# The next batch's key and value products made one step earlier on TensorE, in an attention and expert kernel

## The chip, the cores and the metric

The kernel runs on one core of a Trainium2 chip. Time is device time of one execution in microseconds (us); the figure compared is the median over runs. The kernel before takes 921.34 us (median of 3, 919.35 to 921.98). For a kernel of this length about 0.3%, some 2.8 us, can be told from no change.

## The reference

For 16 batches of 256 rows of width 256 there is a cross attention of 16 heads against 77 context rows, with a residual, and then a mixture of 8 experts of which each row takes the two best, with a residual again. The key and value products of the change are `kh` and `vh`:

```python
qh = proj(q, w_q, b_q); kh = proj(k, w_k, b_k); vh = proj(v, w_v, b_v)
scores = jnp.einsum('bhqd,bhkd->bhqk', qh, kh) / jnp.sqrt(jnp.float32(D_K))
attn = jax.nn.softmax(scores, axis=-1)
ctx = jnp.einsum('bhqk,bhkd->bhqd', attn, vh)
...
x = x + _L0_xattn_ref(_layernorm(x, axis=-1), ctx_1024, ctx_1024, ...)
x = x + _L0_ffn_ref(_layernorm(x, axis=-1), router_w, gate_w, up_w, down_w)
```

## The kernel before

Each engine has its own program, written out by hand in a fixed order; semaphores alone tie the engines together. The first part, some 340 us, is attention and routing, a pipeline over batches; the rest is the experts, tile by tile of 128 routed rows.

Every product is made of float16 halves: a number is held as a high part and a low part, and a product is three matmuls (lines 564 to 566).

A pass of the pipeline is called a round here, numbered by its newest batch n; round 10 is the one that makes the keys and values of batch 10. One round works on six batches at once, each a stage further: n (keys and values), a (queries, first scores), b (softmax), c (output product), r (layer norm and router), z (scatter into the experts' regions in DRAM). The rounds 6 to 15 run in a hardware loop of two rounds a turn, the others are unrolled. The rounds 0 to 15 have an n; the two after them have none.

A round has eight steps u, one for each unit of four heads and 128 rows of batch b. In step u TensorE does, in this order: the scores of the unit two ahead (`score`, into bank 0 or 1), the weighing of values of the unit two back (`weigh_values`, 12 small matmuls), `take_high` of the unit one back (line 640, which subtracts the high half so that the low half is left), `turn_probs` of unit u (line 633), and then whatever the table `extra` lists for that step: turned rows, query products, output products, the router, and `project_k` with `project_v`. Those two write bank 5 and wait for the context's low half (`cx_lo_ready`, from GpSimd's line 1590), for the queries' low half of the batch before (`q_lo_ready`, VectorE's line 1154) and for the keys and values before (`kv_full`).

Around a unit the work goes: scores, VectorE's maximum (line 1162) and subtraction (line 1168), ScalarE's exponential (line 872), `turn_probs`, ScalarE's high half (line 878), `take_high`, ScalarE's low half (line 905, units 0 to 6) or VectorE's (line 1173, unit 7), `weigh_values`. A score waits for the subtraction of the unit two before it, since that frees its bank. In its program ScalarE has, for step u, the low half of unit u - 1, the exponential of unit u + 1, the high half of unit u; each must be done before the next begins.

GpSimd scatters the routed rows with four indirect DMAs a round (line 1642), the last of them near the end of the round. The new keys go from bank 5 through VectorE (lines 1134 and 1142), GpSimd (line 1597) and eight DMAs of SyncE (line 363) into the block form that the scores of batch n read in step 6 of the following round.

Of the kernel before, what the change touches and what calls it, by code (L numbers as in the profile page):

```python
# [91 lines left out]
def build(nc, x, ctx_t, w_q, b_q, w_k, b_k, w_v, b_v, w_o, b_o, router_w, gate_w, up_w, down_w, out):  # L92
# [4 lines left out]
    with ExitStack() as stack:  # L97
# [258 lines left out]
        def rows_at(j):  # L356

            return j.plus % 2 + (2 if j.reg is None and j.plus >= B - 2 else 0)
# [25 lines left out]
        def is_first(j):  # L384

            return bool(j) and j.reg is None and j.plus == 0
# [9 lines left out]
        def unit(c, b, a, u):  # L396


            at, v = (c, u + UNITS) if u < 0 else (b, u) if u < UNITS else (a, u - UNITS)
            return (at, v) if at else None  # L400
# [159 lines left out]
        def _(pe):  # L560
# [52 lines left out]
            def score(i, par, u):  # L613
                t, v = divmod(u, UNITS // NT)
                m, half = divmod(v, 2)
                if u == 0:

                    after(pe, q_lo_ready, i.value(KC, KC))
                    after(pe, kd_ready, i.value(SPREAD, SPREAD))

                after(pe, shifted, i.value(UNITS, u - 1))
                keys = [k_diag[:, par, l, m, half * HG:(half + 1) * HG, :].rearrange("p h k -> p (h k)") for l in range(2)]
                three(ps_score[u % 2][:, 0:HG * KS],
                      lambda c: q_hi[:, par, m, t * P:(t + 1) * P], lambda c: q_lo[:, par, m, t * P:(t + 1) * P],
                      lambda c: keys[0], lambda c: keys[1], 1).then_inc(s_made, 1)

            def turn_probs(i, u):

                after(pe, exp_ready, i.value(UNITS, u + 1))
                low_done(pe, i, u - 2)  # L630
                for h in range(HG):

                    mm = pe.matmul(ps_probs[u % 2][0:KS, h * P:(h + 1) * P], probs[:, u % 2, h, :], ident[:], is_transpose=True,  # L633
                                   start=h == 0, stop=h == HG - 1)
                mm.then_inc(p_turned, 1)

            def take_high(i, u):

                after(pe, pt_hi_ready, i.value(UNITS, u + 1))
                pe.matmul(ps_probs[u % 2][0:KS, :], minus16[0:KS, 0:KS], pt_hi[:, u % 2, :],  # L640
                          start=False, stop=True, skip_group_check=True).then_inc(p_rest, 1)

            def weigh_values(i, par, u):
                t, v = divmod(u, UNITS // NT)
                if u == 0:

                    after(pe, v_part, i.value(2, 2))
                if v == 0:

                    after(pe, att_ready, i.value(NT, t))  # L650

                low_done(pe, i, u)
                for g in range(HG):
                    h = v * HG + g
                    mm = three(ps_att[:, h * VW:(h + 1) * VW],
                               lambda c: pt_hi[:, u % 2, g * P:(g + 1) * P], lambda c: pt_lo[:, u % 2, g * P:(g + 1) * P],
                               lambda c: v_parts[:, par, 0, h, :], lambda c: v_parts[:, par, 1, h, :], 1)
                mm.then_inc(pv_made, 1)
# [22 lines left out]
            def turn_x2(r, par):  # L681

                after(pe, row_ready, r.value(2, 2))
                after(pe, slots_ready, r.value(1))
                parts = rows[:, par, :, 0:D].bitcast(F16)
                for c in range(KC):
                    for l in range(2):
                        for t in range(NT):
                            mm = pe.transpose(ps_x2t[:, c, l, t * P:(t + 1) * P],
                                              parts[:, t, l * D + c * P:l * D + (c + 1) * P], ident16[:])  # L690
                mm.then_inc(x2_turned, 1)
# [23 lines left out]
            def body(n, a, b, c, r, z):  # L715
                extra = {0: [(z, ranks)],
                         1: [(not is_first(a) and a, turn_x), (c, turn_att)],
                         2: [(a, project_q)],
                         3: [(c, project_o)],
                         4: [(r, lambda r: turn_x2(r, rows_at(r)))],  # L720
                         5: [(r, router)],
                         7: [(n, project_k), (is_first(n) and n, turn_x), (n, project_v)]}
                for u in range(UNITS):
                    if at := unit(c, b, a, u + 2):
                        score(at[0], at[0].plus % 2, at[1])
                    if at := unit(c, b, a, u - 2):
                        weigh_values(at[0], at[0].plus % 2, at[1])
                    if (at := unit(c, b, a, u - 1)) and at[1] in LOW_ON_ACT:
                        take_high(*at)
                    if b:  # L730
                        turn_probs(b, u)
                    for at, stage in extra.get(u, []):
                        if at:
                            stage(at)
# [72 lines left out]

            counts = []
            batches(pe, body, last_rounds)

            counts += [tile_count(pe, e) for e in range(E // 2, E)]
# [906 lines left out]
```

## Time and profile before

| | |
|---|---|
| median of the runs | 921.34 us |
| the profiled execution | 920.03 us |
| its span | 918.1 us |
| TensorE matmuls busy | 854.1 us, 93% of the span |
| VectorE busy | 601.9 us, 66% |
| ScalarE busy | 478.9 us, 52% |
| GpSimd busy | 298.5 us, 33% |
| mean granted clock of TensorE | 0.971 |

Matmuls overlap, and their ends are modelled, so the 93% says little about how near TensorE is to its peak. In a row of the timeline stand the start, the time of one, the engine, the line, the operation, what it writes from what, and in brackets how long the engine was idle before it and who ended that. PE is TensorE, DVE VectorE, ACT ScalarE, POOL GpSimd, SP SyncE.

### The profile page before, as it was taken

The page shows a single profiled execution, that of the slowest core. Times are in us where ns is not written, and L with a number is a line of the kernel's source. Part 1 is how long each engine was busy: PE and PEld are TensorE (multiplying, and loading weights), DVE is VectorE, ACT ScalarE, POOL GpSimd, SP SyncE. Part 2 cuts the span into 40 slices and gives each one's busy share as a digit, 9 for nine tenths or more (in the row PEclk, how much of TensorE's full clock was granted, in tenths as well). Part 3 has the DMA queues.
Part 4 walks back from the last instruction along what each step waited for, and adds up shares of the span by engine and source line. Part 5 has one row for each costly group of instructions (what it writes and reads, how often), then busy time and mean ns, then how long its engine had stood idle before and what let it go on. Part 6 is the DMA issues. An engine that isn't in the chain of part 4 may idle for free.

```text
span 918.1 us, 31885 instructions
## 1 busy us (share of the span) xinstructions
PE 854.1 (93%) x11936; PEld 777.5 (85%) x11936; DVE 601.9 (66%) x1932; ACT 478.9 (52%) x900; POOL 298.5 (33%) x427
## 2 busy tenths in 40 slices
PE   5898898989998889799999999999999999999995
PEld 3777777777777778688999999999999999999995
DVE  7779787888788776467466447546655647544542
ACT  5778677777777776345244325334434425332331
POOL 4789343343444425342221122222112222221112
PEclk8999998999999979899999999999999999999998
DMA  6211322222223253496256236324624732223221
GB/s 219 77 46 47 97 80 65 65 66 79 67 65 94 79 158 90 102 197 162 35 95 138 35 59 140 68 29 100 127 35 78 154 59 33 31 30 36 35 35 18
DMA packets 109875, 74.03 MB, mean 81 GB/s; under 512 B 66444, under 2 KB 99802, under 8 KB 109818
## 3 DMA queue, kind: packets, MB, share of 16 engines
q1 hardware_dynamic: 83898, 36.09, 16.0%
q0 software_dynamic: 13536, 19.85, 12.1%
q10 hardware_dynamic: 12384, 17.35, 7.4%
q8 instruction: 34, 0.56, 0.3%
q14 instruction: 23, 0.19, 0.1%
HBM read 36.27 MB, written 26.80 MB: 69 GB/s over the span
## 4 chain that ended last, share of the span: by engine, by line
PE 58%; issue 3%; DVE 2%; DMA 2%; ACT 1%; POOL 1%; SPq 0%; ACTq 0%; DVEq 0%; POOLq 0%
PE bank L564 13%; PE bank L566 13%; PE bank L565 13%; PE bank L759 6%; PE bank L760 6%; PE bank L761 6%; DMA raw_tail<-expert_rows 1%; PE bank L640 1%; PE bank L633 1%; DVE e_lo L1296 0%; DVE h_full L1432 0%; ACT h_hi L947 0%; DMA expert_rows<-rows,slot_u 0%; DVE h_lo L1438 0%; ACT pt_hi L878 0%
## 5 line engine op out<-in xcount | busy, mean ns | idle before, releaser
L564 PE MATMUL bank<-xg,e_hi 128*128 128x128 f16 x2176 | 374.8, 220 | 4.2 <-DVE xg L1407 2.3
L566 PE MATMUL bank<-xg,e_lo 128*128 128x128 f16 x2176 | 374.9, 220 | 2.1 <-issue 2.1
L565 PE MATMUL bank<-xg,e_hi 128*128 128x128 f16 x2176 | 374.8, 220 | 1.1 <-issue 1.1
L1665 POOL DMA_INDIRECT out<-y_sb,tok_row x67 | 108.2, 1615 | 425.7 <-DVE y_sb L1427 404.1
L564 PEld LDWEIGHTS bank<-xg,e_hi 128*128 128x128 f16 x2176 | 214.0, 98 | 7.6 <-DVE xg L1407 3.3
L566 PEld LDWEIGHTS bank<-xg,e_lo 128*128 128x128 f16 x2176 | 214.1, 98 | 2.3 <-issue 2.3
L565 PEld LDWEIGHTS bank<-xg,e_hi 128*128 128x128 f16 x2176 | 214.0, 98 | 2.2 <-issue 0.8
L942 ACT ACTIVATE g_act<-bank 128x512 f32<-128x512 f32 x136 | 81.1, 597 | 223.0 <-PE bank L566 207.2
L1432 DVE SCALAR_TENSOR_TENSOR h_full<-bank,g_act 128x512 f32<-128x512 f32 x136 | 94.0, 691 | 121.2 <-ACT g_act L942 117.0
L759 PE MATMUL bank<-e_hi,h_hi 128*128 128x256 f16 x544 | 148.8, 274 | 3.0 <-DVE h_lo L1438 2.4
L760 PE MATMUL bank<-e_lo,h_hi 128*128 128x256 f16 x544 | 148.6, 273 | 0.1
L761 PE MATMUL bank<-e_hi,h_lo 128*128 128x256 f16 x544 | 148.6, 273 | 0.0
L947 ACT ACTIVATE h_hi<-h_full 128x512 f16<-128x512 f32 x136 | 85.6, 630 | 105.8 <-DVE h_full L1432 105.8
L1438 DVE TENSOR_TENSOR h_lo<-h_full,h_hi 128x512 f16<-128x512 f32 x136 | 94.4, 694 | 50.4 <-ACT h_hi L947 46.6
L905 ACT ACTIVATE pt_lo<-bank 77x512 f16<-77x512 f32 x112 | 66.1, 591 | 49.5 <-PE bank L640 46.7
L633 PE MATMUL bank<-ident,probs 128*77 128x128 f32 x512 | 83.3, 288 | 0.0
L1642 POOL DMA_INDIRECT expert_rows<-rows,slot_u x64 | 63.6, 993 | 45.5 <-DMA expert_rows<-rows,slot_u 22.0
L633 PEld LDWEIGHTS bank<-ident,probs 128*77 128x77 f32 x512 | 69.5, 157 | 7.3 <-issue 1.7
L878 ACT ACTIVATE pt_hi<-bank 77x512 f16<-77x512 f32 x128 | 74.2, 579 | 2.8 <-PE bank L633 2.0
L872 ACT ACTIVATE probs<-probs 128x308 f32<-128x308 f32 x128 | 58.0, 453 | 28.1 <-DVE probs L1168 25.8
L1168 DVE TENSOR_TENSOR probs<-bank,row_max 128x308 f32<-128x308 f32 x128 | 60.3, 471 | 3.1 <-PE bank L633 2.6
L1162 DVE TENSOR_REDUCE row_max<-bank 128x4 f32<-128x308 f32 x128 | 59.8, 467 | 2.5 <-issue 1.6
(184 smaller groups left out, 1678.8 us busy)
## 6 DMA issues: line engine op xcount, KB each, us to landing
e_stage<-in_gate_w ACTq DMA_DIRECT2D x24, 256.0 KB
e_stage<-in_up_w ACTq DMA_DIRECT2D x22, 256.0 KB
e_stage<-in_down_w ACTq DMA_DIRECT2D x20, 256.0 KB
expert_rows<-pads SPq DMA_DIRECT2D x8, 530.0 KB
xin<-in_x SPq DMA_DIRECT2D x16, 256.0 KB, 2.8
xres<-in_x SPq DMA_DIRECT2D x16, 256.0 KB
out<-x SPq DMA_DIRECT2D x16, 256.0 KB
k_diag<-k_parts SPq DMA_DIRECT2D x124, 9.6 KB
```

The costliest lines, as they stand in the source:

```text
L564: pe.matmul(dst, a_hi(c), b_hi(c), start=c == 0, stop=False)
L565: pe.matmul(dst, a_hi(c), b_lo(c), start=False, stop=False)
L566: mm = pe.matmul(dst, a_lo(c), b_hi(c), start=False, stop=ends and c == chunks - 1)
L633: mm = pe.matmul(ps_probs[u % 2][0:KS, h * P:(h + 1) * P], probs[:, u % 2, h, :], ident[:], is_transpose=True, start=h == 0, stop=h == HG - 1)
L759: pe.matmul(ps_y[:, 0:D], h_hi[:, f, :], e_hi[:, parity, at:at + D], start=f == 0, stop=False)
L760: pe.matmul(ps_y[:, 0:D], h_hi[:, f, :], e_lo[:, parity, at:at + D], start=False, stop=False)
L761: mm = pe.matmul(ps_y[:, 0:D], h_lo[:, f, :], e_hi[:, parity, at:at + D], start=False, stop=f == FC - 1)
L942: act.activation(g_act[:, s, :], ps_gate[s][:], ACT.Silu, scale=1.0 / WS).then_inc(silu_ready, 1)
L947: act.activation(h_hi[:, s * FS:(s + 1) * FS, :].rearrange("p f t -> p (f t)"), h_full[:, s, :], ACT.Copy).then_inc(h_hi_ready, 1)
L1432: dve.scalar_tensor_tensor(h_full[:, s, :], ps_up[s][:], H_DOWN, g_act[:, s, :], ALU.mult, ALU.mult).then_inc(h_ready, 1)
L1438: dve.tensor_tensor(h_lo[:, s * FS:(s + 1) * FS, :].rearrange("p f t -> p (f t)"), h_full[:, s, :], h_hi[:, s * FS:(s + 1) * FS, :].rearra ...
L1665: pool.indirect_dma_start(out, bass.IndirectOffsetOnAxis(tok_from[:], 0), y_from[:], None, compute_op=ALU.add).then_inc(added, 16)
```

## The change

One entry of TensorE's table moves from step 7 to step 6. The instructions are the same; other engines' programs are unchanged.

```diff
@@ -719,7 +719,7 @@
                          3: [(c, project_o)],
                          4: [(r, lambda r: turn_x2(r, rows_at(r)))],
                          5: [(r, router)],
-                         7: [(n, project_k), (is_first(n) and n, turn_x), (n, project_v)]}
+                         6: [(n, project_k), (is_first(n) and n, turn_x), (n, project_v)]}
                 for u in range(UNITS):
                     if at := unit(c, b, a, u + 2):
                         score(at[0], at[0].plus % 2, at[1])
```

On TensorE, in a round of the loop, from `turn_probs` of unit 6 (bank 2) to the first score of the next round (bank 0), the program before reads as follows. The rows on `cx_hi` into bank 5 are the keys, those of 77x256 the values, the rows on `k_diag` scores, those on `v_parts` weighed values.

```order
L633 MATMUL bank2<-ident,probs 77x128 [waits lo_by_act,exp_ready]
...
L564 MATMUL bank1<-k_diag,q_hi 128x308 [waits shifted]
...
L564 MATMUL bank4<-v_parts,pt_hi 128x17 [waits lo_by_act]
...
L640 MATMUL bank2<-pt_hi,minus16 77x512 [waits pt_hi_ready]
L633 MATMUL bank3<-ident,probs 77x128 [waits lo_by_act,exp_ready]
...
L564 MATMUL bank5<-cx_hi,w_hi 128x77 [waits kv_full,q_lo_ready,cx_lo_ready]
...
L564 MATMUL bank5<-w_hi,cx_hi 77x256
...
L564 MATMUL bank0<-k_diag,q_hi 128x308 [waits shifted]
```

And the same stretch of TensorE in the changed program:

```order
L633 MATMUL bank2<-ident,probs 77x128 [waits lo_by_act,exp_ready]
...
L564 MATMUL bank5<-cx_hi,w_hi 128x77 [waits kv_full,q_lo_ready,cx_lo_ready]
...
L564 MATMUL bank5<-w_hi,cx_hi 77x256
...
L564 MATMUL bank1<-k_diag,q_hi 128x308 [waits shifted]
...
L564 MATMUL bank4<-v_parts,pt_hi 128x17 [waits lo_by_act]
...
L640 MATMUL bank2<-pt_hi,minus16 77x512 [waits pt_hi_ready]
L633 MATMUL bank3<-ident,probs 77x128 [waits lo_by_act,exp_ready]
...
L564 MATMUL bank0<-k_diag,q_hi 128x308 [waits shifted]
```

The 18 matmuls of keys and values have moved ahead of a score, twelve weighing matmuls, `take_high` of unit 6 and `turn_probs` of unit 7. In round 1, where there is no batch b yet, TensorE has only scores beside them, and the move looks so:

```order
 L566 MATMUL bank0<-k_diag,q_lo 128x308
-L564 MATMUL bank1<-k_diag,q_hi 128x308
-L565 MATMUL bank1<-k_diag,q_hi 128x308
-L566 MATMUL bank1<-k_diag,q_lo 128x308
 L564 MATMUL bank5<-cx_hi,w_hi 128x77 [waits kv_full,q_lo_ready,cx_lo_ready]
...
 L566 MATMUL bank5<-w_hi,cx_lo 77x256
+L564 MATMUL bank1<-k_diag,q_hi 128x308
+L565 MATMUL bank1<-k_diag,q_hi 128x308
+L566 MATMUL bank1<-k_diag,q_lo 128x308
 L564 MATMUL bank0<-k_diag,q_hi 128x308 [waits shifted]
```

Here the second score of batch 0 goes behind the keys and values of batch 1. In round 0 nothing else stands in steps 6 and 7.

## Rows read from the trace of the kernel before

**Rows 1.** Waits from 85 to 320 us: who waited for whom, us, times, longest.
```profile
ACT pt_lo L905 <- PE bank L640: 32.0, 37, 2.6
PE bank L564 <- DVE probs L1168: 7.8, 14, 0.8
PE bank L640 <- issue: 2.6, 7, 0.4
PE bank L640 <- ACT pt_hi L878: 1.5, 5, 0.4
```
**Rows 2.** Timeline of PE, ACT, DVE, POOL at the end of round 10.
```profile
197.48 0.29 PE L564 MATMUL bank<-k_diag,q_hi 128*128 128x308 f16 x1
198.71 0.41 PE L640 MATMUL bank<-pt_hi,minus 77*77 77x512 f16 x1 [0.36 <-issue]
199.00 0.97 POOL L1642 DMA_INDIRECT expert_rows<-rows,slot_u  x1 [0.30 <-issue]
199.40 0.20 PE L564 MATMUL bank<-cx_hi,w_hi 128*128 128x77 f16 x1
200.49 0.29 PE L564 MATMUL bank<-k_diag,q_hi 128*128 128x308 f16 x1
200.56 0.59 ACT L905 ACTIVATE pt_lo<-bank 77x512 f16<-77x512 f32 x1 [1.90 <-PE bank L640]
201.41 0.58 ACT L878 ACTIVATE pt_hi<-bank 77x512 f16<-77x512 f32 x1
202.02 0.69 DVE L1173 TENSOR_TENSOR pt_lo<-bank,pt_hi 77x512 f16<-77x512 f32 x1 [1.59 <-ACT pt_hi L878]
203.15 0.30 PE L564 MATMUL bank<-k_diag,q_hi 128*128 128x308 f16 x1 [0.82 <-DVE probs L1168]
```
**Rows 3.** Timeline, one step of the first round without new keys and values.
```profile
316.31 0.41 PE L640 MATMUL bank<-pt_hi,minus 77*77 77x512 f16 x1
316.41 0.97 POOL L1642 DMA_INDIRECT expert_rows<-rows,slot_u  x1 [0.30 <-issue]
317.98 0.59 ACT L905 ACTIVATE pt_lo<-bank 77x512 f16<-77x512 f32 x1 [0.81 <-PE bank L640]
```
**Rows 4.** Timeline of round 10: the last inputs of the moved matmuls.
```profile
192.95 0.48 POOL L1590 TENSOR_TENSOR cx_lo<-cx,cx_hi 128x154 f16<-128x154 f32 x1
193.66 0.47 DVE L1154 SCALAR_TENSOR_TENSOR q_lo<-bank,bq,q_hi 128x256 f16<-128x256 f32 x1
```
**Rows 5.** Timeline of PE, ACT, POOL at the end of round 6.
```profile
115.05 0.29 PE L564 MATMUL bank<-k_diag,q_hi 128*128 128x308 f16 x1
116.29 0.41 PE L640 MATMUL bank<-pt_hi,minus 77*77 77x512 f16 x1 [0.37 <-ACT pt_hi L878]
116.60 0.95 POOL L1642 DMA_INDIRECT expert_rows<-rows,slot_u  x1 [2.71 <-DMA expert_rows<-rows,slot_u]
116.73 0.59 ACT L905 ACTIVATE pt_lo<-bank 77x512 f16<-77x512 f32 x1 [0.50 <-PE bank L640]
117.58 0.58 ACT L878 ACTIVATE pt_hi<-bank 77x512 f16<-77x512 f32 x1
117.86 0.96 POOL L1642 DMA_INDIRECT expert_rows<-rows,slot_u  x1 [0.31 <-issue]
119.38 0.29 PE L564 MATMUL bank<-k_diag,q_hi 128*128 128x308 f16 x1
```
**Rows 6.** Busy time by stretch: length, PE, PEld, DVE, ACT, POOL, granted clock, DMA.
```profile
54.43:56.66 2.23, 2.23 (x21) 1.73 (x20) 1.74 (x7) 1.27 (x3) 2.17 (x4) 0.54 0.00 0
95.30:97.58 2.28, 2.28 (x22) 1.77 (x21) 1.89 (x14) 0.84 (x2) 1.60 (x2) 0.53 0.17 60
159.38:161.44 2.06, 2.06 (x19) 1.88 (x18) 1.07 (x2) 1.02 (x4) 0.00 (x0) 0.50 0.00 0
```
**Rows 7.** Timeline of DVE at the end of round 3, of ACT at that of round 5.
```profile
57.68 0.69 DVE L1173 TENSOR_TENSOR pt_lo<-bank,pt_hi 77x512 f16<-77x512 f32 x1 [0.32 <-ACT pt_hi L878]
97.86 0.59 ACT L905 ACTIVATE pt_lo<-bank 77x512 f16<-77x512 f32 x1 [1.73 <-PE bank L640]
```

## The prediction

> **What bounds the kernel now.** I read the page first, for where TensorE is not full: its row of slices has gaps in the first part, the attention, and none worth the name after it, and the moved matmuls lie in that first part alone. Then the waits, to see who stops whom there [rows 1]. ScalarE waits 32.0 us for `take_high` (L640), TensorE 7.8 us in 14 waits for VectorE's subtraction before a score. So in the rounds TensorE is one link of a ring, not the bound. Then the timeline where the rounds meet, which is where the change works.
>
> At the end of round 10 [rows 2] `take_high` of unit 6 starts at 198.71 and ends, as modelled, at 199.12. ScalarE's L905, which waits for it alone, starts at 200.56, 1.44 us later. From there the ring runs without a gap: L905, the exponential, the high half of unit 7 at 201.41, VectorE's L1173 at 202.02 after 1.59 us of idling, the subtraction, and TensorE's score at 203.15, which had stood idle for 0.82 us. The keys and values, 199.40 to 200.49 (1.09 us), lie under that wait of ScalarE.
>
> What holds L905? The last indirect DMA of the round occupies GpSimd from 199.00 to 199.97, and L905 starts 0.59 us after. I find this in nine rounds (5, 7 and 9 to 15), L905 starting 0.59 to 0.69 us after the end of the last scatter. The first round without an n has it too [rows 3]: `take_high` ends at 316.72, the scatter at 317.38, L905 starts at 317.98, 0.60 us after it, and no keys or values follow there. In round 6 the scatters come later [rows 5]: `take_high` ends at 116.70, 0.10 us after the first of the pair has begun, and L905 starts 0.03 us later. So I take it as a hold: while the second half of a pair of scatters is under way, TensorE's signals reach ScalarE only 0.6 us after the pair. I don't know its mechanism.
>
> By the Trainium skill, "Perfetto Trace Analysis", section on the Tensor engine's instruction lifecycle, TensorE's reported end is an estimate and its signal comes only after PSUM has acknowledged the write. By that the 1.44 us might be TensorE's own late end, and the keys and values behind it the cause. Rows 3 speak against it; what it would give is the second rival.
>
> **The change part by part.** It adds and removes nothing, on TensorE or on any other queue; SyncE's and GpSimd's DMAs stay where they are. 18 matmuls, 1.09 us at the full clock, move from behind `turn_probs` of unit 7 to ahead of the score in step 7. I work out each part with the old times.
>
> *A new wait of the moved matmuls: nothing.* They would start at 197.48 in round 10 [rows 2]. Their inputs are complete at 193.43 and 194.13 [rows 4], over 3 us earlier; the bank's earlier reader is done since the round's start.
>
> *An earlier start of the keys' way to SyncE: nothing.* VectorE takes them in its own order, behind L1173 and the subtraction, over 2 us after the last of them [rows 2].
>
> *`take_high` of unit 6.* It is 1.09 us later, less the 0.36 us that TensorE idles before it now: 0.73 us. `turn_probs` of unit 7 follows by as much.
>
> *The nine held rounds.* In round 10 `take_high` would end at 199.85, before 200.56. L905 starts when the hold ends, as now; `turn_probs` of unit 7, behind which the keys start at 199.40 now, is done by some 200.3, before 201.41, and the score that moves to 199.85 in step 0 isn't waited for. The weighing that follows needs L905 either way. So eight of the nine cost nothing, 0 to 0.1 us each. The cover is the hold; without it each would cost 0.7 us.
>
> *Round 5* is the ninth: its stretch from the score to the keys runs at a granted clock of 0.53, nearly the lower level of 1.2 GHz [rows 6]. The 1.09 us become some 1.9, `take_high` ends at about 98.5, and L905 starts then and not at 97.86 [rows 7]: 0.7 us; 0 if the clock is high there, 0.9 if it stays low.
>
> *Round 6* has no hold now, and its ring has no idle time: the last score of [rows 5] waits for nobody. `take_high` ends 0.72 us later, at 117.42, which is 0.82 us after the first scatter's start. Rows 3 and 5 don't tell whether a signal still passes then: 0.10 us after the first start it passes, 0.31 us after the second it doesn't. If it passes, L905 is 0.7 us later. If not, L905 starts at 118.82 + 0.6 = 119.42 and not at 116.73: 2.7 us. `turn_probs` of unit 7, which the high half at 117.58 needs, would end at 117.85, as the second scatter starts. I take 2.3, nearer the held end.
>
> *Round 3* is at a granted clock of 0.54 in that stretch [rows 6]. The moved matmuls take up to 2.2 us there, but the score and weighing behind them then get the full clock: `turn_probs` ends some 1.5 us later, and VectorE's L1173, which waits for ScalarE already [rows 7], by up to 1.7. At the full clock it would be 0.7. I take 1.0, since the low stretch need not fall on the same place.
>
> *Round 8* is at the lower clock throughout, and the keys and values take 2.06 us [rows 6]. There TensorE, not the ring, sets the next score, and its work is the same: 0 to 0.4, I take 0.3. In round 2 VectorE reaches L1173 late by itself; 0 to 0.2, I take 0.2. Rounds 1 and 4: the same, 0 to 0.5, I take 0.
>
> The sum is 0.7 + 2.3 + 1.0 + 0.3 + 0.2 = 4.5 us; of the low ends 1.4, of the high ends, held rounds included, 7.2. The profiled execution took 920.0 us, so 924.5; it lies 1.3 below the median of the runs, and on the median of 921.3 it makes 925.8. The experts, after 350 us, only start later.
>
> **The rivals.** *No change.* If in the timed executions round 6 is held as rounds 9 to 15 are, and the low clock misses the ends of rounds 3 and 5, only 0.7 + 0.2 are left, and at most a round more: 921.3 + 1.2 = 922.5. For it: nine rounds of eleven that scatter are held already. Against it: round 6's scatters are late because of a DMA wait of 2.71 us [rows 5], which the program's order causes.
>
> *Faster, as the hold belongs to TensorE.* If the 18 matmuls behind `take_high` delay its signal, they no longer do. Round 10's L905 would start at 199.87 and not 200.56; nine such rounds give 6.2 us, and the 2.0 us of rounds 3, 6 (0.7) and 8 remain: 921.3 - 4.2 = 917.1. It decides as soon as L905 starts within 0.1 us of `take_high`'s end in the loop. Against it are rows 3 and the steady 0.6 us behind GpSimd.
>
> *Faster, as the gap is filled.* TensorE's idling before `take_high` is 2.6 + 1.5 = 4.1 us in 12 waits [rows 1]. If TensorE were the bound of the rounds, filling it would give 921.3 - 4.1 = 917.2. The idle 0.82 us before the score [rows 2] speaks against that. The Trainium skill's "Perfetto Trace Analysis", section Matmul Optimizations, wants matmuls back to back in batches, since the engine scales its power with use; here every stretch at the low clock that I looked at is densely busy [rows 6], and the change adds no work.
>
> *Slower in every round.* If the hold doesn't cover the 0.73 us, because the whole ring, the scatters too, moves with `take_high`, 13 rounds pay it: 9.5 us, 930.8.
>
> **How the numbers follow.** The forecast has 0.55, no change 0.25, the two faster ones together 0.13, slower in every round 0.07. A measurement here can tell 0.3%, 2.8 us. The forecast's own range is 922.7 to 928.5; some 0.08 of it lies under 2.8 us. So slower has 0.47 + 0.07 = 0.54, the same 0.25 + 0.08 = 0.33, faster 0.13. The range that should hold the time 8 times in 10 goes from 919.0, which leaves out the faster cases, to 930.0, short of a loss in every round. The granted clock's low stretches, which may fall elsewhere, are in it with some 2 us.
>
> **What would show it.** In the trace after, the moved matmuls start right behind `turn_probs` of unit 6 without a wait, and `take_high` of unit 6 has no idle time before it. In rounds 9 to 15 L905 still starts about 0.6 us after the last scatter, and a round is as long as before. Round 6's L905 starts over 2 us later in its round. The prediction is wrong if a round of the loop has changed its length by over 0.3 us, if L905 starts ahead of the scatter's end, or if the low clock's total has changed by more than 3 us.

## The result and the profile after

The changed kernel took 925.0 us in the median (917.8 to 930.6), the kernel before beside it 919.6 (914.5 to 922.0). The ratio is 1.0077, with a 95% interval of 1.0046 to 1.0107: slower by 7.1 us, 4.2 to 9.8. The medians alone lie 5.4 us apart. The profiled executions lie closer together, 923.5 against 920.0 us (spans 921.6 and 918.1).

The first 60 us of the attention in both, first before and then after (columns: stretch, its length, busy time of PE, PEld, DVE, ACT, POOL with counts, granted clock of TensorE, DMA share, GB/s):

```profile
0.00:60.00 60.00, 44.39 (x473) 35.37 (x474) 45.81 (x157) 38.97 (x74) 41.17 (x90) 0.91 0.41 124
```
```profile
0.00:60.00 60.00, 43.35 (x477) 34.23 (x477) 45.88 (x158) 39.48 (x75) 41.08 (x89) 0.97 0.39 124
```

The clock favoured the profiled execution after: 0.97 against 0.91 in the first 60 us. By round (from the first taking of new keys, L1134, in one round to that in the next), rounds 2 and 3 are 0.15 and 0.65 us shorter after, and round 8, which before had a mean granted clock of 0.78 (its end at 0.50 [rows 6]), is 20.56 us and not 22.44. So the two traces are compared round by round where the clock is the same.

The rounds 10, 11, 12 and 15 have the full clock in both: 20.27, 20.09, 20.26 and 20.13 us before, 20.42, 20.46, 20.52 and 20.29 after. Round 13 before (20.10) and 14 after (20.54) belong to them. The means are 20.17 and 20.45: 0.28 us more in each. Round 6, at the full clock in both, went from 19.17 to 20.70 us. Round 5, with a stretch at the lower clock in both, went from 21.84 to 23.11.

The end of round 10 after, from the timeline (start, time of one, engine, line, operation, idle time before it and who ended it), answers to [rows 2]:

```profile
199.52 0.20 PE L564 MATMUL bank<-cx_hi,w_hi 128*128 128x77 f16 x1
...
200.93 0.98 POOL L1642 DMA_INDIRECT expert_rows<-rows,slot_u  x1 [0.30 <-issue]
...
201.31 0.39 PE L640 MATMUL bank<-pt_hi,minus 77*77 77x512 f16 x1
...
202.75 0.59 ACT L905 ACTIVATE pt_lo<-bank 77x512 f16<-77x512 f32 x1 [2.04 <-PE bank L640]
...
204.21 0.69 DVE L1173 TENSOR_TENSOR pt_lo<-bank,pt_hi 77x512 f16<-77x512 f32 x1 [1.14 <-ACT pt_hi L878]
...
205.34 0.30 PE L564 MATMUL bank<-k_diag,q_hi 128*128 128x308 f16 x1 [0.82 <-DVE probs L1168]
```

The moved matmuls start without a wait, and `take_high` has no idle time ahead of it. It ends at 201.70, before the scatter does (201.91), so by the prediction's hold L905 should start as before. But L905 starts 0.84 us behind the scatter, not 0.59. From there on the ring is the old one: L1173 1.46 us behind L905 in both, the score 1.13 us behind L1173 in both. Round 11 is the other kind, in which `take_high` ends behind the scatter:

```profile
221.29 0.97 POOL L1642 DMA_INDIRECT expert_rows<-rows,slot_u  x1 [0.30 <-issue]
...
222.27 0.39 PE L640 MATMUL bank<-pt_hi,minus 77*77 77x512 f16 x1
...
223.21 0.59 ACT L905 ACTIVATE pt_lo<-bank 77x512 f16<-77x512 f32 x1 [1.54 <-PE bank L640]
```

L905 starts 0.95 us behind the scatter, and still 0.55 behind `take_high`. The two kinds alternate in rounds 9 to 14, and 15 is of the first: 0.81 to 0.88 us in the one, 0.95 and 0.96 in the other. Before, nine rounds showed 0.59 to 0.69. These 0.2 to 0.35 us, 0.24 in the mean of the five rounds at the full clock, are nearly the whole growth of a round (0.28). Round 6, which answers to [rows 5]:

```profile
117.22 0.96 POOL L1642 DMA_INDIRECT expert_rows<-rows,slot_u  x1 [2.65 <-DMA expert_rows<-rows,slot_u]
...
117.50 0.39 PE L640 MATMUL bank<-pt_hi,minus 77*77 77x512 f16 x1
...
118.49 0.96 POOL L1642 DMA_INDIRECT expert_rows<-rows,slot_u  x1 [0.30 <-issue]
118.56 0.59 ACT L905 ACTIVATE pt_lo<-bank 77x512 f16<-77x512 f32 x1 [1.66 <-PE bank L640]
```

L905 starts 0.67 us after `take_high`, just as the second scatter has begun: the signal came 0.36 us behind the end of the first scatter (118.54 and 118.18), so the first held it for 0.65 us, and the second did not.

Of the waits from 85 to 320 us after, the lines that answer to [rows 1]: ScalarE's wait for `take_high` has grown from 32.0 to 34.9 us, TensorE's for the subtraction from 7.8 to 10.7.

```profile
ACT pt_lo L905 <- PE bank L640: 34.9, 42, 2.5
...
PE bank L564 <- DVE probs L1168: 10.7, 16, 1.5
```

### The profile page after: what moved, and what is told of

It is laid out like the page before. It is cut to its first block, busy times and chain, and to the rows that moved or that the text cites. A ratio compares the mean times of both kernels' runs of the same rounds, so it can differ in the third digit from the quotient of the medians.

```text
span 921.6 us, 31885 instructions
## 1 busy us (share of the span) xinstructions
PE 850.2 (92%) x11936; PEld 775.1 (84%) x11936; DVE 600.7 (65%) x1932; ACT 480.3 (52%) x900; POOL 298.6 (32%) x427
## 4 chain that ended last, share of the span: by engine, by line
PE 60%; issue 3%; DVE 2%; ACT 1%; POOL 1%; DMA 0%; DVEq 0%; another core or an unknown queue 0%; POOLq 0%; ACTq 0%
PE bank L564 13%; PE bank L566 13%; PE bank L565 13%; PE bank L759 6%; PE bank L761 6%; PE bank L760 6%; PE bank L633 1%; PE bank L640 1%; DMA expert_rows<-rows,slot_u 0%; DVE e_lo L1296 0%; DVE h_full L1432 0%; DVE h_lo L1438 0%; ACT pt_hi L878 0%; POOL rows L1622 0%; ACT h_hi L947 0%
## 5 line engine op out<-in xcount | busy, mean ns | idle before, releaser
L905 ACT ACTIVATE pt_lo<-bank 77x512 f16<-77x512 f32 x112 | 66.2, 591 | 55.0 <-PE bank L640 51.6
L564 PEld LDWEIGHTS bank<-v_parts,pt_hi 77*128 77x128 f16 x512 | 43.5, 97 | 27.9 <-ACT pt_lo L905 13.0
L564 PE MATMUL bank<-v_parts,pt_hi 77*128 77x17 f16 x512 | 52.1, 173 | 14.4 <-ACT pt_lo L905 7.9
```

Of the source, the lines that this page charges most:

```text
L564: pe.matmul(dst, a_hi(c), b_hi(c), start=c == 0, stop=False)
```

## Where the 0.3 us of a held round come from

The trace also records the semaphores. Around the end of round 10 after, TensorE's signals stand as follows (the matmuls' starts from the timeline; of the signals only the distances matter):

| last matmuls of | started | signal | behind the one before |
|---|---|---|---|
| keys and values | 199.52 to 200.5 | 202.52 | |
| score of unit 0, next batch | 200.61 | 202.57 | 0.05, 3 matmuls |
| weighing | 201.00 | 202.69 | 0.13, 12 |
| `take_high` of unit 6 | 201.31 | 202.73 | 0.03, 1 |
| `turn_probs` of unit 7 | 201.53 | 202.79 | 0.06, 4 |
| score of unit 1 | 201.97 | 202.84 | 0.05, 3 |

What TensorE began over 2.5 us is signalled within 0.32 us, in the order of the matmuls: 23 of them behind the first signal, some 14 ns each. Before, `take_high` came near the head of this queue, 0.03 us behind the weighing (200.51 and 200.54), with `turn_probs` 0.06 and the keys and values 0.24 us behind it. So my theory after the result was: while the round's second pair of scatters is under way TensorE's signals are held; afterwards they are passed on one by one, and `take_high`'s place in that queue sets L905. The change put 18 matmuls ahead of it, and moved the score and the weighing that stood ahead of it already into the hold. The rivals: the loss is TensorE's own time ahead of `take_high`; or it belongs to the first rounds; or it goes with the clock's low stretches.

The first pair of a round holds signals in the same way, in both kernels. In round 11 before, the router's last matmul ended at 215.81 and its signal came at 217.09, 0.61 us behind the end of the second scatter of that pair (216.48); in rounds 5 to 15 before, this signal is 0.9 to 1.9 us late, against 0.01 us in round 4, which has no scatters. Only TensorE is held: in the traces before and after, every signal of VectorE and ScalarE that I could put to its instruction between 80 and 310 us came within 0.1 us of the instruction's end.

## The experiments

All ratios are to the kernel before, run on the same chip beside them.

| kernel | median | before | ratio (95%) |
|---|---|---|---|
| keys alone moved | 921.8 | 921.1 | 1.0011 (0.9988 to 1.0035) |
| four wide spares | 919.9 | 921.1 | 0.9997 (0.9973 to 1.0020) |
| 34 narrow spares | 935.0 | 921.1 | 1.0150 (1.0106 to 1.0193) |
| four scatters close | 958.4 | 921.1 | 1.0412 (1.0379 to 1.0445) |
| keys and values in step 5 | 921.9 | 918.2 | 1.0043 (1.0023 to 1.0063) |
| 16 narrow spares ahead | 918.2 | 918.2 | 1.0002 (0.9977 to 1.0028) |
| 16 narrow spares behind | 919.4 | 918.2 | 1.0005 (0.9975 to 1.0035) |
| scatters one apart, before | 908.4 | 918.2 | 0.9878 (0.9851 to 0.9904) |
| scatters one apart, after | 915.6 | 918.2 | 0.9957 (0.9929 to 0.9985) |
| scatters one apart, 34 narrow | 918.6 | 918.2 | 1.0003 (0.9969 to 1.0038) |
| scatters ahead of the split | 923.6 | 918.2 | 1.0060 (1.0038 to 1.0082) |
| change in the loop alone | 925.0 | 919.7 | 1.0047 (1.0029 to 1.0066) |

**Keys alone moved.** `project_k` (12 matmuls) to step 6, the values stay in step 7.

```diff
-                         7: [(n, project_k), (is_first(n) and n, turn_x), (n, project_v)]}
+                         6: [(n, project_k)],
+                         7: [(is_first(n) and n, turn_x), (n, project_v)]}
```

> Only the keys (12 matmuls, 0.43 us of the 1.09) move to step 6; the values stay in step 7. Theory H, hold and drain: while the second half of a pair of scatters runs, TensorE's completions are kept back and then handed out in order, some 10 ns for each matmul, so ScalarE's low half of unit 6 (L905) starts at the scatter's end + 0.6 us + the matmuls queued ahead of take_high. Then it starts 0.7 to 0.8 us after the scatter's end (0.59 to 0.69 before, 0.79 to 0.96 after the whole change) and the time rises by 1 to 4 us. Rival Q, take_high itself is late: it is only 0.43 - 0.36 = 0.07 us later, so a held round loses under 0.1 us and the time rises by under 1 us. Rival C, the low stretches of TensorE's clock make the difference: the time goes with their total in each run and not with the place of the keys.

In the held rounds L905 starts 0.75 to 0.89 us behind the scatter, 0.79 in the mean, 0.16 more than before, though `take_high` ends no later against the scatters. In eight or nine rounds that is 1.4 us, 0.15%, which the time can neither show nor exclude. The lag is not all, though: the six rounds at the full clock (9, 10 and 12 to 15) take 20.44 us in the mean, 0.27 more than before and as long as after the whole change. The other 0.1 us lies between L905 and the last scatter of the next round, and no run shows what causes it.

**Four wide spares.** Four matmuls of 128x512 into a bank that nobody reads yet, ahead of `take_high` in step 7; the kernel's later lines move by 8 (L905 is L913).

```diff
+                for _ in range(4):
+                    pe.matmul(ps_c[:], ones16[:], w_hi[:, 0, :, :].rearrange("p c e -> p (c e)"), start=True, stop=True)
...
+                    if u == UNITS - 1 and n and z:
+                        spare(c)
```

> The kernel before with four spare matmuls of 512 columns (some 0.86 us of TensorE) ahead of take_high in step 7, from round 5 on; their results are read by nobody. Theory H, counting matmuls: in the held rounds L905 starts 0.6 to 0.75 us after the scatter's end, as before, since four more completions take some 0.04 us; the time rises by 0 to 4 us, from round 6 and rounds that are not held. If the drain goes by columns, L905 comes up to 0.8 us later and the time rises by 8 us. Rival Q, take_high itself is late: it starts 0.5 us later in every round from 5 on, and the time rises by 5 us, as with the narrow ones.

One held round in the timeline:

```profile
196.77 1.02 PE L717 MATMUL bank<-w_hi,ones 128*128 128x512 f16 x4
...
197.50 0.97 POOL L1650 DMA_INDIRECT expert_rows<-rows,slot_u  x1 [0.30 <-issue]
197.63 0.38 PE L640 MATMUL bank<-pt_hi,minus 77*77 77x512 f16 x1
199.16 0.59 ACT L913 ACTIVATE pt_lo<-bank 77x512 f16<-77x512 f32 x1 [1.94 <-PE bank L640]
```

0.86 us of TensorE (196.77 to 197.63) cost no time that can be measured, and L913 starts 0.69 us behind the scatter here, 0.73 in the mean of seven rounds (in round 12, whose pair started 1.38 us apart and not 1.28, it was 0.60). As far as TensorE's time goes, the hold is the cover that the prediction took it for.

**34 narrow spares.** The same place with 34 matmuls of 128x8.

```diff
+                for _ in range(34):
+                    pe.matmul(ps_c[:, 0:8], ones16[:], w_hi[:, 0, 0, 0:8], start=True, stop=True)
```

> The kernel before with 34 spare matmuls of 8 columns (some 0.86 us of TensorE at 25 ns each, as long as the four wide ones) at the same place; their results are read by nobody. Theory H, counting matmuls: 34 more completions of some 10 ns wait to be handed out, so L905 starts 0.9 to 1.0 us after the scatter's end in the held rounds, 0.3 us later than with the wide ones, and the time rises by 3 to 7 us. If the drain goes by columns, L905 stays at 0.6 to 0.7 us. Rival Q: the same as with the wide ones, about 5 us.

It lost 14 us, and by a way that I had not expected: TensorE itself stops.

```profile
205.58 0.97 POOL L1650 DMA_INDIRECT expert_rows<-rows,slot_u  x1 [1.57 <-DMA expert_rows<-rows,slot_u]
...
205.91 0.84 PE L717 MATMUL bank<-w_hi,ones 128*128 128x8 f16 x28
206.86 0.97 POOL L1650 DMA_INDIRECT expert_rows<-rows,slot_u  x1 [0.31 <-issue]
...
206.93 0.20 PE L717 MATMUL bank<-w_hi,ones 128*128 128x8 f16 x2 [0.18 <-issue]
...
207.68 0.17 PE L717 MATMUL bank<-w_hi,ones 128*128 128x8 f16 x1 [0.56 <-issue]
208.39 0.24 PE L717 MATMUL bank<-w_hi,ones 128*128 128x8 f16 x3 [0.54 <-issue]
...
208.49 0.39 PE L640 MATMUL bank<-pt_hi,minus 77*77 77x512 f16 x1
```

28 of the 34 run in a row, then they come by twos and ones, and only 0.56 us after the pair's end (207.83) TensorE runs freely again; `take_high` is late by itself, and L913 follows it at once. So in the hold TensorE can run ahead only by so much. In ten of the eleven rounds it stopped so, after 27 to 31; in round 6, where the spares ran ahead of the pair, it did not stop. By the Trainium skill, "TensorE: Matmul & The Clock Gate", section "Back-to-back issue gap", weight loads and matmuls are pipelined through a reorder window of 64. 27 to 31 pairs are 54 to 62 instructions, which is near, though other matmuls were held as well; that this window is what fills, no run here shows. As a test of the queue the run fails; fewer spares were needed (below).

**Four scatters close.** GpSimd no longer waits between the first and the second pair.

```diff
-                    scatter(z, z.plus % 2, 2)
+                    scatter(z, z.plus % 2, 0)
```

> The kernel before, with the four scatters of a round issued one behind the other, without a wait for the one two ahead (0.3 us between them instead of 1.4 after the second). Theory H: the last scatter ends some 0.9 us earlier, at the end of round 10 at 199.1 and not 199.97, L905 starts 0.6 us after it, and a held round is 0.7 to 0.9 us shorter: 5 to 8 us less in all. If the hold is no matter of GpSimd (rivals Q and C), the rounds keep their length and the time stays within 1 us.

The expectation missed: 4% slower, not faster. The timeline of the middle of round 10 (`remote` stands where the profile names no engine of this core), and the busy times of one us in it (length, then PE, PEld, DVE, ACT, POOL, clock, DMA share, GB/s):

```profile
210.49 0.39 PE L640 MATMUL bank<-pt_hi,minus 77*77 77x512 f16 x1
211.58 0.97 POOL L1642 DMA_INDIRECT expert_rows<-rows,slot_u  x1 [0.30 <-issue]
213.61 0.48 DVE L1162 TENSOR_REDUCE row_max<-bank 128x4 f32<-128x308 f32 x1 [2.13 <-remote]
213.76 0.59 ACT L905 ACTIVATE pt_lo<-bank 77x512 f16<-77x512 f32 x1 [3.44 <-remote]
```
```profile
212.00:213.00 1.00, 0.00 (x0) 0.00 (x0) 0.00 (x0) 0.00 (x0) 0.55 (x1) 1.00 0.20 72
```

From 212 to 213 none of these engines but GpSimd works. VectorE and ScalarE both wait for results of TensorE that were ready by 210.9 and 211.7, until 1.1 us after the last scatter. The hold has moved to an earlier step and has no other work to hide behind; a round is 23.5 to 24.0 us, and the granted clock from 80 to 310 us falls to 0.86.

**Keys and values in step 5.** They are then over before the hold begins.

```diff
-                         5: [(r, router)],
-                         7: [(n, project_k), (is_first(n) and n, turn_x), (n, project_v)]}
+                         5: [(r, router), (n, project_k), (is_first(n) and n, turn_x), (n, project_v)]}
```

> The keys and values of the next batch at the end of step 5, behind the router, instead of step 7. Theory (TensorE's signals are held while the second pair of scatters is under way, and are then passed on one after the other, some 14 ns for each matmul that stands in the queue ahead): the 18 matmuls are over before the hold begins and no longer stand ahead of take_high of unit 6; the ring is 0.7 us later through steps 5 and 6, which the hold covers. L905 at the end of rounds 9 to 15 starts 0.60 to 0.76 us after the last scatter, as before, a round of the loop is 20.1 to 20.3 us, and the time lies 0 to 2 us over the kernel before. Rival (whatever is put into the ring ahead of the last take_high delays the round, held or not): each of nine rounds pays 0.3 to 0.7 us, +3 to +7 us, and L905 starts 0.8 us or more after the scatter.

The time is the rival's, +4 us, the lag in half of the rounds the theory's. Four of the rounds 8 to 15 do what the theory says: L905 (all lines of the other engines are one lower here, so L904) 0.60 to 0.68 us behind the scatter, and 20.3 to 20.4 us a round where the clock is full. In rounds 11, 13 and 15 it goes as here, in round 11:

```profile
218.31 0.97 POOL L1641 DMA_INDIRECT expert_rows<-rows,slot_u  x1 [0.30 <-issue]
219.11 0.59 ACT L877 ACTIVATE pt_hi<-bank 77x512 f16<-77x512 f32 x1 [0.56 <-PE bank L633]
...
219.76 0.41 PE L640 MATMUL bank<-pt_hi,minus 77*77 77x512 f16 x1 [1.03 <-issue]
...
220.20 0.59 ACT L904 ACTIVATE pt_lo<-bank 77x512 f16<-77x512 f32 x1 [0.50 <-PE bank L640]
```

Here the hold catches an earlier signal, that of `turn_probs`, which ended at 217.78: L877, which waits for it, starts 1.33 us later, and `take_high` and L904 are late with it. Rounds 9, 11, 13 and 15 take 21.1 to 21.6 us; each of them also has a stretch at the lower clock (mean 0.90 to 0.92), and how much of the loss is which, this run doesn't show.

**16 narrow spares, ahead of `take_high` and behind it.** Few enough for TensorE not to stop. The second kernel has the same 16 one place later.

```diff
+                for _ in range(16):
+                    pe.matmul(ps_c[:, 0:8], ones16[:], w_hi[:, 0, 0, 0:8], start=True, stop=True)
```

> The kernel before with 16 spare matmuls of 128x8 (of no use to the result) ahead of take_high in step 7, some 0.4 us of TensorE, fewer than the 28 to 30 that ran in a row in the run with 34. Theory (queue of signals, some 14 ns for each matmul in it): L905 starts 0.62 + 0.22 = 0.84 us after the last scatter (0.78 to 0.92) in the held rounds, though take_high itself ends before the hold does; about +2 us in all. Rival (TensorE's time counts, and 0.4 us lies under the hold's cover): L905 stays at 0.59 to 0.70 us after the scatter, +0 us. If TensorE itself stops again, as it did with 34, take_high ends over 2.8 us after the first of the pair has begun, and the run says nothing on the queue.

> The kernel before with the 16 spare matmuls of 128x8 in step 7 behind take_high, not ahead of it. Theory (TensorE's signals are passed on in the order of its matmuls): nothing more stands ahead of take_high, and L905 starts 0.59 to 0.70 us after the last scatter in the held rounds, as in the kernel before, where with the 16 ahead it was 0.72 to 0.80. Rival (spare matmuls in the hold delay every signal, wherever they stand): 0.72 to 0.80 us here too. TensorE is 0.4 us later at the keys and values, which no one waits for: the time is 0 to 2 us over the kernel before.

First one round with the 16 ahead, then one with the 16 behind:

```profile
216.67 0.54 PE L717 MATMUL bank<-w_hi,ones 128*128 128x8 f16 x16
217.19 0.41 PE L640 MATMUL bank<-pt_hi,minus 77*77 77x512 f16 x1
217.26 0.97 POOL L1650 DMA_INDIRECT expert_rows<-rows,slot_u  x1 [0.30 <-issue]
218.99 0.59 ACT L913 ACTIVATE pt_lo<-bank 77x512 f16<-77x512 f32 x1 [1.86 <-PE bank L640]
```
```profile
196.80 0.41 PE L640 MATMUL bank<-pt_hi,minus 77*77 77x512 f16 x1 [0.37 <-ACT pt_hi L886]
...
197.04 0.55 PE L717 MATMUL bank<-w_hi,ones 128*128 128x8 f16 x16
197.06 0.97 POOL L1650 DMA_INDIRECT expert_rows<-rows,slot_u  x1 [0.31 <-issue]
198.60 0.59 ACT L913 ACTIVATE pt_lo<-bank 77x512 f16<-77x512 f32 x1 [1.85 <-PE bank L640]
```

`take_high` starts before the pair's second scatter in both. L913 starts 0.76 us behind the scatter in the first (218.23) and 0.57 in the second (198.03). In rounds 8 to 15: 0.72 to 0.80 ahead, 0.50 to 0.64 behind. In round 7 of the first kernel the pair came later, when most of the spares had run: from the pair's start only four matmuls began up to and with `take_high`, and L913 starts 0.56 us behind the scatter. So it is the place in the order that counts. The size is less than the 14 ns a matmul that I had put down: the mean over the rounds, 0.75 us, is 0.12 over the kernel before and 0.17 over the 16 behind, 8 to 11 ns for each of these small ones. In rounds 8 to 15, all at the full clock, a round takes 20.32 us with the 16 ahead and 20.20 with them behind, so the lag lengthens the round in the trace. The times of both kernels are the same as before within 0.35%: what theory expected of the first, about 2 us, lies inside its interval and is not shown by it.

The lag over all kernels, in the rounds whose pair holds L905 and starts 1.26 to 1.28 us apart, round 7 with the 16 ahead left out (matmuls are counted from the pair's first start up to and with `take_high`):

| kernel | rounds | matmuls | `take_high` ends behind the pair's start | L905 behind the last scatter |
|---|---|---|---|---|
| 16 narrow behind | 8 | 13 to 15 | 1.41 us | 0.58 us |
| before | 9 | 14 to 19 | 1.66 | 0.63 |
| four wide | 7 | 17 to 23 | 1.96 | 0.73 |
| 16 narrow ahead | 8 | 29 to 32 | 1.49 | 0.75 |
| keys alone moved | 8 | 17 to 31 | 1.48 | 0.79 |
| after, one kind | 5 | 24 to 33 | 1.97 | 0.83 |
| after, other kind | 4 | 38 | 2.67 | 0.96 |

With the keys alone moved, `take_high` ends earlier than before and L905 still starts later; the four wide spares end `take_high` as late as the first kind of after does, with 0.10 us less lag. The number ahead tells more than the time, though it is no strict rule: 16 narrow ones count less than 12 of the keys.

**Scatters one apart, before and after.** Each scatter waits for the landing of the one before it, so none follows directly on another.

```diff
-                    scatter(z, z.plus % 2, 2)
+                    scatter(z, z.plus % 2, 1)
```

> The kernel before, but each scatter waits for the one before it to land, not for the one two before: no two follow on each other. Theory A (the hold comes from two scatters of a round following on each other): L905 of unit 6 starts within 0.1 us of take_high's end in most rounds, which takes 0.7 to 1.4 us from each of nine rounds: 6 to 12 us faster. Theory B (each scatter holds the signals by itself for some time behind its start): the holds are shorter but more, and fall on other steps, the next round's among them: -3 to +5 us. The last scatter then ends in the next round, some 2 to 3 us later than now.

> The changed kernel (keys and values at the end of step 6) with the scatters one apart, as in the run that took the hold away. Theory (the hold is what covers take_high; without it the change costs what TensorE is later): take_high of unit 6 and all that hangs on it come 0.5 to 0.75 us later in each of 9 to 11 rounds; a round is 19.4 to 19.6 us and not 18.88, and the time lies 5 to 8 us over the kernel before with the scatters one apart (908.4), at 913 to 917. Rival A (the loss of the change has nothing to do with the hold, it is some 0.3 us a round by itself): 911 to 912, a round of 19.1 to 19.2 us. Rival B (without the hold the order is as good as the other): 907 to 910, a round of 18.8 to 19.0 us.

One round of each, before and then after the change:

```profile
212.86 0.97 POOL L1642 DMA_INDIRECT expert_rows<-rows,slot_u  x1 [3.57 <-DMA expert_rows<-rows,slot_u]
...
213.01 0.41 PE L640 MATMUL bank<-pt_hi,minus 77*77 77x512 f16 x1 [0.37 <-ACT pt_hi L878]
213.46 0.59 ACT L905 ACTIVATE pt_lo<-bank 77x512 f16<-77x512 f32 x1 [0.50 <-PE bank L640]
```
```profile
213.94 0.97 POOL L1642 DMA_INDIRECT expert_rows<-rows,slot_u  x1 [2.74 <-DMA expert_rows<-rows,slot_u]
...
215.49 0.39 PE L640 MATMUL bank<-pt_hi,minus 77*77 77x512 f16 x1
215.91 0.59 ACT L905 ACTIVATE pt_lo<-bank 77x512 f16<-77x512 f32 x1 [1.03 <-PE bank L640]
```

L905 now starts 0.03 to 0.04 us after `take_high` in rounds 9 to 15 of both, in the first of the two here with a scatter under way. A single scatter can still hold a signal, as theory B has it, but not for as long. In round 6 after the change:

```profile
116.63 0.96 POOL L1642 DMA_INDIRECT expert_rows<-rows,slot_u  x1 [3.86 <-DMA expert_rows<-rows,slot_u]
...
116.97 0.39 PE L640 MATMUL bank<-pt_hi,minus 77*77 77x512 f16 x1
117.98 0.59 ACT L905 ACTIVATE pt_lo<-bank 77x512 f16<-77x512 f32 x1 [1.61 <-PE bank L640]
```

`take_high` ends at 117.36, the scatter at 117.59, and L905 starts at 117.98, 0.62 us behind `take_high` and 0.39 behind the scatter. In rounds 9 to 15 the last `take_high` does not fall into such a hold. Without the change a round falls from 20.17 to 18.88 us there (but round 7, 22.8), and the kernel is 1.2% faster, 9.8 us by the medians: the time of theory A. This beats both kernels. With the change a round is 19.33 to 19.40 us, 0.49 more, and the kernel 915.6, 7.2 us over the 908.4; the two ratios divide to 1.0080. So where no hold covers them the moved matmuls cost the ring directly, a little under the 0.7 us that the prediction named for that.

**34 narrow spares with the scatters one apart.**

> The kernel before with the 34 spare matmuls of 128x8 ahead of take_high in step 7, and the scatters one apart. Theory (it is the hold that stops TensorE after 28 to 30 of them): without the hold all 34 run in a row in 0.85 to 1.0 us, no spare matmul has idle time of 0.5 us ahead of it, L905 starts within 0.1 us of take_high's end, and the round is 0.5 to 0.9 us longer than 18.88: 5 to 9 us over the 908.4 of the kernel before with the scatters one apart. Rival (so many narrow matmuls stop TensorE by themselves): the last few again come one by one at 0.5 to 0.6 us, the round is over 20 us, and the time lies over 920.

```profile
237.01 1.18 PE L717 MATMUL bank<-w_hi,ones 128*128 128x8 f16 x34
238.04 0.39 PE L640 MATMUL bank<-pt_hi,minus 77*77 77x512 f16 x1
238.47 0.59 ACT L913 ACTIVATE pt_lo<-bank 77x512 f16<-77x512 f32 x1 [1.00 <-PE bank L640]
```

All 34 run with at most 0.25 us from one start to the next, against 0.7 us with the pairs, and L913 follows at once: it was the hold of the pair that stopped TensorE. In round 11 L913 came 0.37 us behind `take_high`, 0.67 behind a single scatter. A round is 19.1 to 19.5 us in rounds 9 to 15. In all it lost 10 us against 908.4 and not 5 to 9; its rounds 7 and 8 took 22.6 and 20.6 us, at a mean granted clock of 0.81 and 0.96, which I did not follow up.

**Scatters ahead of the split.** GpSimd scatters before it splits the next context.

```diff
+                if z:
+                    scatter(z, z.plus % 2, 2)
                 if n:
                     split_cx(n)
...
-                if z:
-                    scatter(z, z.plus % 2, 2)
```

> The kernel before, with the scatters ahead of the splitting of the context on GpSimd's queue, so that they start 1.5 to 2 us earlier. Theory A (the hold stops the ring for its own length wherever it falls): L905 in step 7 is prompt (within 0.1 us of take_high), but step 6 or the end of step 5 gets a wait of 0.7 to 1.4 us instead: -2 to +3 us. Theory B (the hold costs only because take_high of unit 6, on which the rest of the round hangs, lies in it): nine rounds gain 0.6 to 0.8 us: 5 to 7 us faster. If the split context comes too late for the keys, TensorE waits for it at the keys: then the round is longer by that wait.

Neither theory was tested. The first pair moved by about 1 us, but the second waits for the first to land and did not move (197.66 in round 10, 197.72 before), and the hold stayed on `take_high`. What is new is that the keys wait for the split context; that the loss of 0.6% comes from this wait is likely and not shown:

```profile
200.32 0.48 POOL L1590 TENSOR_TENSOR cx_lo<-cx,cx_hi 128x154 f16<-128x154 f32 x1
...
200.86 0.21 PE L564 MATMUL bank<-cx_hi,w_hi 128*128 128x77 f16 x1 [0.77 <-POOL cx_lo L1590]
```

**The change in the loop alone.** Rounds 6 to 15 changed, rounds 0 to 5 as before.

```diff
-                         7: [(n, project_k), (is_first(n) and n, turn_x), (n, project_v)]}
+                         6 if n and n.reg is not None else 7: [(n, project_k), (is_first(n) and n, turn_x), (n, project_v)]}
```

> The change made in the rounds 6 to 15 alone (those of the hardware loop); the rounds 0 to 5, which are unrolled, keep the keys and values at the end of step 7. Theory: of the change's 7 us (4 to 10), the loop's held rounds pay 0.28 us each by the periods of the two traces (20.45 against 20.17 us at the full clock), nine of them 2.5 us, and round 6 some 1.5: 4 us, ratio 1.003 to 1.006; the remaining 2 to 3 us belong to the rounds 1 to 5. Rival A (all of it lies in the loop): ratio 1.007 to 1.009. Rival B (all of it lies in the unrolled rounds, and the 0.28 us are made up for elsewhere): 0.999 to 1.002.

1.0047 is 4.3 us (2.7 to 6.1), the theory's size. L905 starts 0.79 to 0.98 us behind the scatter in rounds 7 to 15, as in the kernel after. Whether the unrolled rounds cost anything is open: by the ratios some 2.8 of the change's 7.1 us are left for them, within wide intervals, and by the medians next to nothing (5.2 us for the loop alone, 5.4 for the whole change, each against its own kernel before).

## Why the prediction was right and wrong

The predicted 925.8 us and the measured 925.0 agree, but not by the predicted sum, and in part by luck: the forecast was 4.5 us on a median of 921.3, and the kernel before took 919.6 beside the new one, so that the measured step is 5.4 us by the medians and 7.1 by the ratio. Three of the signs that it named did not show: L905 did not stay 0.6 us behind the last scatter, a round did not keep its length, and L905 of round 6 starts 1.17 us later in its round, not over 2.

- *Nothing on other queues, no new wait of the moved matmuls:* as predicted. The keys start at 199.52 without idle time; VectorE takes them at its old place.
- *`take_high` 0.73 us later:* roughly. Measured from the last scatter's end it went from 0.85 before that end to 0.21 before it in round 10, 0.64 later; in the other kind of round, 1.1 later (from 0.68 before to 0.40 behind, in round 11).
- *The held rounds cost nothing, 0 to 0.1 us each:* this step failed. They cost 0.28 us each, over 2 us in the eight of them in the loop. The cover was real for TensorE's time, as the four wide spares show. What I left out is that a hold is also a queue: the signals held come out in the order of the matmuls, and I had moved 18 matmuls ahead of the one signal that ScalarE waits for. In place of the predicted 0.6 us L905 came 0.81 to 0.96 us behind the scatter. "As now" was the wrong reading of [rows 2 and 3], since in both `take_high` stood near the head.
- *Round 6, 2.3 us:* over-sized. 1.5 us, as the first scatter held the signal for 0.65 us and it passed as the second began; L905 started 1.34 us after the first one's start. The two ends of the range, 0.7 and 2.7, held it.
- *Rounds 5, 3, 2 and 8, 2.2 us together:* not to be read from this pair of traces. Round 5 grew by 1.27, with the lower clock in another place; rounds 2, 3 and 8 became shorter after, since the low stretches that [rows 6] show lay elsewhere. Round 8 was also misread: before, it had the lower clock at its end and in one stretch earlier (0.78 in the mean), not throughout. The run with the change in the loop alone leaves between nothing and some 2.8 us for the rounds up to 5, where I had 1.9.
- *The clock's low stretches:* named as a matter of 2 us in the range. The profiled pair differs by 3.5 us and the timed runs by 7.1; round 8 alone gave 1.9 us back after. In the timed runs the clock may have gone the other way: the changed kernel's had 0.974 in the mean, the kernel before 0.977 to 0.979 beside the experiments, where 0.01 of clock goes with 4 to 6 us. By these figures I estimate that some 2 us of the 7.1 go with the clock; whether the change lowers it, no run shows.
- *No change:* no. Round 6 was not held as rounds 9 to 15 are and grew by 1.5 us, and the held rounds were not free.
- *Faster, as the hold belongs to TensorE:* no. L905 is tied to the scatters in both kernels, and goes free in rounds 9 to 15 when they are spaced. The rule of the Trainium skill behind it ("Perfetto Trace Analysis", section on the Tensor engine's instruction lifecycle: the reported end is an estimate, the signal comes after it) agrees with the traces in that L905 came up to 1.44 us behind the modelled end of `take_high` before; the keys and values behind `take_high` were not the cause.
- *Faster, as the gap is filled:* no. `take_high` has no idle time ahead of it after, and the kernel is slower.
- *Slower in every round:* nearer the truth than its chance of 0.07 said. By the rounds at equal clock the held rounds do pay, by a mechanism that I had not thought of, 0.28 us and not 0.73.

## What to carry to other kernels

An engine whose signals are held by someone else is good cover for more work, but only behind the signal that is waited for: ahead of it, each matmul takes a place in the queue that follows, which the traces show; for the spares and the keys alone, some 1 us in all, the timed runs can't. Before work is arranged around such a hold, try to remove the hold: one number in GpSimd's scatters gave 10 us here, the orders of TensorE's table that were tried at best nothing. And where the traces of a pair differ in their clock, compare rounds at equal clock, not spans.

## What the runs showed of the hardware

- While one indirect DMA of a pair follows close on the other (starts 1.26 to 1.35 us apart), TensorE's signals reach no other engine until about 0.6 us after the second one's end, 1.1 us with four in a row. This holds for both pairs of a round. Some signals pass between the two (round 6 after: 0.36 us behind the first one's end).
- A single one, over 2 us behind the one before, can hold a signal too: in two cases ScalarE started 0.39 and 0.67 us behind its end (0.62 and 0.37 us behind `take_high`, in round 6 after the change and round 11 with the 34 spares, scatters one apart). Others pass in it at once (0.03 us from `take_high` to L905).
- VectorE's and ScalarE's signals are not held by the same scatters (all that could be put to an instruction came within 0.1 us of its end, before and after).
- After a pair TensorE's signals pass in the order of the matmuls, 8 to 14 ns for each.
- In the hold of a pair TensorE runs on for 27 to 31 small matmuls and stops. The Trainium skill, "SBUF — State Buffer", section "Who interferes with whom", holds that TensorE and ScalarE never wait on anyone at the ports of the state buffer. By the traces TensorE did stop during GpSimd's scatters, for 0.54 and 0.56 us in one go, and ScalarE waited only for TensorE's signals; whether a port has to do with it no run shows.
- Open: what exactly is blocked; why some signals pass during a scatter and others do not; and whether the queue is as long in executions without the profiler. The timed runs agree with it (4.3 us for the loop) but don't show it round by round.
